# A two-layer graph network on one core: the first transpose of the second attention moved behind the last residual product, and the row buffers and VectorE's work regrouped

**Profiler page.** The page is one execution under the profiler, slowest core; times in us unless marked ns, Lnnn a source line. Parts: engine busy times, 40 slices in busy tenths (PEclk is TensorE's granted clock), DMA queues, the critical chain, the costliest instruction groups (busy, mean ns, idle before and its releaser), DMA issues.

```text
span 1286.3 us, 21106 instructions
## 1 busy us (share of the span) xinstructions
PE 1113.9 (87%) x8043; PEld 928.0 (72%) x8043; DVE 1031.8 (80%) x1739; ACT 651.3 (51%) x1080; POOL 162.4 (13%) x155
## 2 busy tenths in 40 slices
PE   3878747888889887557999999999979999999996
PEld 1334435666666665347999999999969888888885
DVE  7987479999999999988763349999989675358874
ACT  0323588999999997432231026666651322223332
POOL 2000000000000000211431001111150105330111
PEclk9999968999999999688999999999999999999998
DMA  3000220202012020372023541020304103435221
GB/s 130 1 26 37 74 73 37 80 1 81 32 50 81 1 86 13 121 217 80 2 83 119 213 138 48 28 74 1 132 17 165 45 26 111 154 124 188 73 72 46
DMA packets 39859, 98.95 MB, mean 77 GB/s; under 512 B 4467, under 2 KB 17147, under 8 KB 39765
## 3 DMA queue, kind: packets, MB, share of 16 engines
q1 hardware_dynamic: 39766, 97.66, 22.4%
HBM read 70.74 MB, written 26.90 MB: 76 GB/s over the span
## 4 chain that ended last, share of the span: by engine, by line
PE 40%; DVE 38%; issue 13%; ACT 4%; DVEq 2%; DMA 1%; POOL 1%; SPq 0%; POOLq 0%; ACTq 0%
PE psum L879 13%; DVE R L1485 13%; PE psum L961 12%; PE psum L989 8%; DVE R L1473 6%; DVE R L1631 5%; DVE R L1621 4%; PE psum L777 2%; DVE LC L1348 2%; DVE et_lo L1648 1%; PE psum L942 1%; DVE LC L1349 1%; PE psum L677 1%; ACT LC L1095 1%; DVE stats L1493 1%
## 5 line engine op out<-in xcount | busy, mean ns | idle before, releaser
L818 PE MATMUL psum<-ident,R 128*128 128x128 f32 (+3 forms) x1200 | 161.2, 283 | 71.5 <-ACT R L1110 71.1
L818 PEld LDWEIGHTS psum<-ident,R 128*128 128x128 f32 (+3 forms) x1200 | 130.8, 144 | 114.0 <-ACT R L1110 98.7
L1485 DVE CUSTOM_DVE_ANT_0 R<-R,LC 128x1250 f32<-128x1250 f32 x120 | 176.0, 1467 | 0.0
L1110 ACT ACTIVATE R<-R,row_max 128x1250 f32<-128x1250 f32 x120 | 161.1, 1343 | 29.3 <-DVE row_max L1485 27.4
L879 PE MATMUL psum<-w_hi,x1T_hi 128*128 128x256 f32 (+1 forms) x480 | 137.8, 287 | 20.1 <-issue 13.2
L832 PE MATMUL psum<-R 128*64 128x256 f32 (+3 forms) x1200 | 150.1, 390 | 0.3 <-ACT R L1120 0.3
L1120 ACT COPY R<-psum 128x1280 f32<-128x1280 f32 x120 | 143.0, 1192 | 0.6 <-PE psum L818 0.6
L879 PE MATMUL psum<-w_lo,x1T_hi 128*128 128x256 f32 (+1 forms) x480 | 136.8, 285 | 0.0
L879 PE MATMUL psum<-w_hi,x1T_lo 128*128 128x256 f32 (+1 forms) x480 | 136.7, 285 | 0.0
L1918 POOL TENSOR_TENSOR rstd<-rstd,minus_half 128x1 f32<-128x1 f32 (+1 forms) x40 | 38.6, 964 | 743.9 <-DVE rstd L1498 743.9
L1473 DVE SCALAR_TENSOR_TENSOR R<-R 128x1250 f32<-128x1250 f32 x80 | 122.3, 1529 | 1.3 <-DMA R<-rows_spill 1.3
(11 more groups left out here) (219 smaller groups left out, 2649.8 us busy)
## 6 DMA issues: line engine op xcount, KB each, us to landing
R<-rows_spill SPq DMA_DIRECT2D x20, 625.0 KB, 5.3
rowbuf<-rows_spill SPq DMA_DIRECT2D x14, 625.0 KB, 5.3
lc_spill<-LC SPq DMA_DIRECT2D x9, 625.0 KB
LC<-lc_spill SPq DMA_DIRECT2D x9, 625.0 KB, 5.9
res_spill<-colbuf SPq DMA_DIRECT2D x36, 128.0 KB, 1.9
R<-res_spill SPq DMA_DIRECT2D x9, 512.0 KB, 3.6
R<-in_x_dram SPq DMA_DIRECT2D x1, 3456.0 KB
res_spill<-R SPq DMA_DIRECT2D x9, 384.0 KB
```

Of the source, the lines that this page charges most:

```text
L818: last = e.transpose(turn0[r % 2][0:m, s, 0:n_dst], ring[0:n_dst, r % RING0, s * P:s * P + m], ident[0:n_dst, 0:n_dst])
L1110: e.activation(ring[0:m, r % RING0, :], ring[0:m, r % RING0, :], ACT.Exp, bias=row_max[0:m, r % RING:r % RING + 1], scale=-1.0, accum_out= ...
L1485: e.tensor_tensor_reduce(slot, slot, LC[0:m, i, :], 1.0, MIN_CEILING, ALU.add, ALU.min, row_max[0:m, r % RING:r % RING + 1]).then_inc(S.le ...
```

**Old kernel.**

| | before |
|---|---|
| median of 3 runs | 1289.01 us (1287.97 to 1290.13) |
| the profiled execution | 1287.97 us, span 1286.3 us |
| PE busy | 1113.9 us (87%) |
| DVE busy | 1031.8 us (80%) |
| ACT busy | 651.3 us (51%) |
| POOL busy | 162.4 us (13%) |
| mean granted TensorE clock | 0.955 |
| chain that ended last, by engine | PE 40%, DVE 38%, issue 13%, ACT 4% |
| `least2` (L1786 DVE), mean of one of 8 after 1161.2 us | 1460 ns |
| TensorE's waits after 1156 us | one, 0.7 us, before L972, for ACT R L1246 |

**Task.**

```python
def gat_conv(x, edge_index, W, a_src, a_dst, bias, heads, out_ch, concat):
    xl = (x @ W).reshape(n, heads, out_ch)
    alpha_src = jnp.einsum('nhc,hc->nh', xl, a_src)
    alpha_dst = jnp.einsum('nhc,hc->nh', xl, a_dst)
    e = jax.nn.leaky_relu(alpha_src[src] + alpha_dst[dst], 0.2)
    m = jax.ops.segment_max(e, dst, num_segments=n)
    e = jnp.exp(e - m[dst])
    s = jax.ops.segment_sum(e, dst, num_segments=n)
    alpha = e / (s[dst] + 1e-16)
    out = jax.ops.segment_sum(xl[src] * alpha[:, :, None], dst, num_segments=n)
    ...
h1 = h
h = gat_conv(h, edge_index, W2, a_src2, a_dst2, b2, 1, OUT_DIM, False)
h = layer_norm(h, g2, be2)
h = h + (h1 @ Wr2 + br2)
...
x = _layernorm(x + h)
```

**Patch.** Both parts of both `et2` buffers now lie in one row in R1, where three of the `wr2` tiles lie during the residual products. The `base_sb` tiles and `g2_b` now lie in R3, where `h1T` lies during them. On TensorE `turn_exp2(0)` follows `gemm2(19)` instead of preceding it. On ScalarE `split_xl2(9)` precedes `exp2(0)`, and `exp2(1)` precedes `keep_exp2(0)`. On VectorE `add_residual2(9)` follows `add_residual2(8)` directly, ahead of `leaky2(1)`, and `least2(1)`, all of `rest_xl2` and `leaky2(2)` come before `recip2(0)` and `rest_exp2(0)`. In the diff `turn_row2` and the loops ahead of it are only moved in the text, and their order in TensorE's program stays.

```diff
--- before.py
+++ after.py
@@ -253,12 +253,8 @@
         assert 2 * D <= 2 * N and 5 * D <= RING1 * N + D and RING1 * N <= 2 * NT * C1
         y_bufs = [view(R3, 2 * NT * C1 + b * D, [D]) for b in range(2)] + x1_back
         BASE_TILES = 3
-        et2_at = [("R3", 2 * NT * C1 + w2_words + 4 * D + p * NT * P) for p in range(2)]
-        et2_at += [("R1", RING1 * N + p * NT * P) for p in range(2)]
-        base_at = RING1 * N + 2 * NT * P
-        base_sb = [view(R1, base_at + b * D, [D]) for b in range(BASE_TILES)]
-        g2_b = view(R3, 4 * NT * C1 + 2 * HC, [D])
-        assert et2_at[1][1] + NT * P <= 4 * NT * C1 + 2 * HC and base_at + BASE_TILES * D <= RING * N
+        base_sb = [view(R3, 4 * NT * C1 + b * D, [D]) for b in range(BASE_TILES)]
+        g2_b = view(R3, 4 * NT * C1 + BASE_TILES * D, [D])
         turn2 = turn0[0]
         acc2 = [psum[:, 4 + 2 * b:6 + 2 * b, :].rearrange("p a b -> p (a b)")[:, 0:D] for b in range(2)]
         halves = [(0, BANK), (BANK, D - BANK)]
@@ -294,11 +290,11 @@
         xl2_lo = [made2[f"xl2_lo_{i}"][:, 0, :] for i in range(NT)]
         h1T_hi, h1T_lo = ([made2[f"h1T_{part}_{b}"] for b in range(2)] for part in ("hi", "lo"))
         tiles2 = overlay(
-            ctx, *[(f"et2_{part}_1", *et2_at[2 + p], [NT, P]) for p, part in enumerate(("hi", "lo"))],
-            *[(f"xl2_hi_{i}", "R2", i * HC, [1, D]) for i in range(NT)],
-            *[(f"et2_{part}_0", *et2_at[p], [NT, P]) for p, part in enumerate(("hi", "lo"))])
-        et2_hi, et2_lo = ([tiles2[NT + 2 + p], tiles2[p]] for p in range(2))
-        xl2_hi = [tile[:, 0, :] for tile in tiles2[2:NT + 2]]
+            ctx, *[(f"et2_{part}_{b}", "R1", RING1 * N + (2 * b + p) * NT * P, [NT, P])
+                   for b in range(2) for p, part in enumerate(("hi", "lo"))],
+            *[(f"xl2_hi_{i}", "R2", i * HC, [1, D]) for i in range(NT)])
+        et2_hi, et2_lo, xl2_hi = tiles2[0:4:2], tiles2[1:4:2], [tile[:, 0, :] for tile in tiles2[4:]]
+        assert RING1 * N + 4 * NT * P <= RING * N + 2 * NT * H0
 
 
         class S:
@@ -962,6 +958,32 @@
                                             start=(k == 0 and step == 0), stop=(k == KH - 1 and step == 2))
                 last.then_inc(S.gemm2, 1)
 
+            def turn_row2(piece):
+                c, w = pieces[piece]
+                for i in tiles_of(piece):
+                    m = rows[i]
+                    last = e.transpose(banks[piece][0:1, i * P - c:i * P - c + m], att[0:m, i, 0:1], ident[0:m, 0:m])
+                last.then_inc(S.rows_turned, 1)
+
+            turn_exp1(0)
+            for r in range(ROWS1):
+                if r + 1 < ROWS1:
+                    turn_exp1(r + 1)
+                else:
+                    turn_h1(0)
+                use1(r)
+            for v in range(2 * NT):
+                if v + 1 < 2 * NT:
+                    turn_h1(v + 1)
+                gemm2(v)
+                if v == NT + 4:
+                    e.wait_ge(S.dots2, 2 * NT)
+                    turn_row2(0)
+                    turn_row2(1)
+                if v == NT + 5:
+                    turn_row2(2)
+
+
             def turn_exp2(r):
                 n_dst = rows[r]
                 e.wait_ge(S.exp2, r + 1)
@@ -991,35 +1013,8 @@
                                             stop=(s == NT - 1 and step == 2))
                 last.then_inc(S.used2, 1)
 
-            def turn_row2(piece):
-                c, w = pieces[piece]
-                for i in tiles_of(piece):
-                    m = rows[i]
-                    last = e.transpose(banks[piece][0:1, i * P - c:i * P - c + m], att[0:m, i, 0:1], ident[0:m, 0:m])
-                last.then_inc(S.rows_turned, 1)
-
-            turn_exp1(0)
-            for r in range(ROWS1):
-                if r + 1 < ROWS1:
-                    turn_exp1(r + 1)
-                else:
-                    turn_h1(0)
-                use1(r)
-            for v in range(2 * NT):
-                if v + 1 < 2 * NT:
-                    turn_h1(v + 1)
-                else:
-                    e.wait_ge(S.h1T_lo, 2 * NT)
-                    turn_exp2(0)
-                gemm2(v)
-                if v == NT + 4:
-                    e.wait_ge(S.dots2, 2 * NT)
-                    turn_row2(0)
-                    turn_row2(1)
-                if v == NT + 5:
-                    turn_row2(2)
-
-
+            e.wait_ge(S.h1T_lo, 2 * NT)
+            turn_exp2(0)
             for r in range(NT):
                 if r + 1 < NT:
                     turn_exp2(r + 1)
@@ -1323,12 +1318,12 @@
                     keep_row2(2)
                 if v > NT:
                     split_xl2(v - NT - 1)
+            split_xl2(NT - 1)
 
 
             exp2(0)
+            exp2(1)
             keep_exp2(0)
-            split_xl2(NT - 1)
-            exp2(1)
             for r in range(NT + 1):
                 if r + 1 < NT:
                     keep_exp2(r + 1)
@@ -1870,16 +1865,15 @@
                     rest_xl2(v - NT - 4)
             leaky2(0)
             least2(0)
-            add_residual2(NT - 2)
-            rest_xl2(NT - 4)
+            for i in (NT - 2, NT - 1):
+                add_residual2(i)
             leaky2(1)
+            least2(1)
+            for i in range(NT - 4, NT):
+                rest_xl2(i)
+            leaky2(2)
             recip2(0)
             rest_exp2(0)
-            least2(1)
-            for i in range(NT - 3, NT):
-                rest_xl2(i)
-            add_residual2(NT - 1)
-            leaky2(2)
             for r in range(NT):
                 if r + 2 < NT:
                     least2(r + 2)
```

**Outcome.** New time over old: 1.0093, so slower.

| | before | changed |
|---|---|---|
| median of 6 runs each | 1288.89 us (1287.11 to 1291.18) | 1300.60 us (1299.14 to 1303.36) |
| ratio to before, 95% interval | | 1.0093 [1.0078, 1.0108] |
| the profiled execution | 1287.97 us, span 1286.3 us | 1300.0 us, span 1298.3 us |
| mean granted TensorE clock | 0.955 | 0.955 |

The changed kernel is slower by 11.7 us. The page of its profile shows the same work: as many instructions, and busy times that moved by 3 us at most.

A forecast was written before the change was run, and what follows sets the result against it. TensorE, never waiting from 1161.19 us on, was taken to bound the end: 1289.0 us before, plus 9.0 for the first aggregation product's late start and 3.0 for the slow clock, gave 1301.0 us, range 1296.5 to 1303.5.

The forecast's parts named there:

- What bounds the stage: From 1161.19 us to the end of the last aggregation TensorE never waits; delaying the first product delays the end equally.
- The wait on VectorE: Before the first aggregation product: VectorE idles from about 1150 to 1158 us, then runs 10.9 us of work, to 1168.9.
- GpSimd: Between 1150 and 1155 us its slowing of VectorE no longer counts, since VectorE idles then; no time was priced.
- The clock: After TensorE idles from about 1159.3 to 1168.9 us, half speed for some 6 us loses 3.0 us more.
- The sum: Whole run: 1289.0 + 9.0 for the late first aggregation product + 3.0 for the clock = 1301.0 us.
- The addresses: The moved buffers' new addresses change no duration that the prediction could price.
- The rival: Aggregation: VectorE paces later rows, so the late start is not inherited; about 1288.3 us; faster 0.02, same 0.02.
- the first exponentials long ready: At the first transpose, moved behind the last residual product: exp2(0) is long ready by then; no wait was priced.
- the moved transpose as harmless: First transpose of the exponentials, moved behind the last residual product, which then ends near 1158.0 us; no loss was priced.

**Why the prediction was right.**

The main cause of the 11.7 us (1288.89 to 1300.60) is VectorE's new order. The residual addition of the last tile, which must wait for TensorE's last residual product, stands ahead of 9.5 us of work on VectorE (1159.40 to 1168.91), all of it ready but the last subtraction, and it is that last subtraction, behind all the rest, that TensorE needs for its next transpose. With VectorE's order changed alone, the kernel before took 1300.36 us. The changed kernel, with nothing but that addition moved behind the ready work, took 1294.07 us.

Nearly all of the loss lies in one stretch, from the start of the second-last residual pass to the end of the first aggregation product (`use2(0)`, the product of the transposed exponentials with the node features). It took 30.74 us before and 41.99 us after.

- **What bounds the stage.** The prediction said that TensorE never waits once the first aggregation product has begun, so that a late start delays the end by as much. The changed kernel bears it out: from 1140 us to the end TensorE has one wait, 9.5 us before the second transpose, and each later row of destinations takes 11.6 us (1.09 for the transpose and some 10.5 for the product) before and after. Nothing was given back.
- **The wait on VectorE.** It forecast VectorE idling for the last residual product from about 1150 to 1158 us and then a chain of 10.9 us. VectorE idled 7.47 us, up to 1158.44, and the chain took 10.5 us (1158.42 to 1168.91). The estimate was 0.4 us too long, as the durations of the timeline overlap by about 0.1 us where operations follow each other, and the chain of waits counts this only once.
- **GpSimd.** The prediction said that its slowing of VectorE would no longer count. Right: GpSimd's last two additions ran from 1150.26 to 1153.91 us, VectorE was idle from 1150.98, and its operations after the wait had their short times (1.51 us for the leaky step, against 3.09 at 1152 us before the change).
- **The clock.** It forecast that TensorE would restart at half clock and lose 3.0 us. The trace shows the granted clock at 0.50 (1.2 GHz) from 1169.04 to 1174.00 us; with TensorE kept busy through most of its wait, by 64 transposes that nothing reads, the clock stayed at 1.00 (2.4 GHz) and the stretch was 2.7 us shorter, the whole run 2.2 us. "TensorE: Matmul & The Clock Gate" of the Trainium skill ("What's actually happening") has these same two levels, chosen by how busy the engine has been; the trace agrees. The size came from one place in the kernel before, which was no clean case: there the granted clock was at 0.50 through the whole 5.24 us wait (514.46 to 519.70 us), as it had fallen earlier. That the half clock lasted about as long here (0.50 up to 1174.00 us and 0.77 on average in the 2 us behind it) is in part luck, for with the same work on VectorE the slow restart cost 2.7, 2.6 and 2.0 us in three kernels (as changed, with the old addresses, with VectorE's order alone). And at half clock a pair of matmuls took 0.64 us instead of 0.35, less than double.
- **The sum.** A start 9.0 us late and 3.0 us of clock made 12.0 us. The trace has 8.6 us of delay at full clock (29.84 us from the start of the second-last residual pass to the start of the first aggregation product, against 20.15, less 1.09 us by which the transpose was slow) and 2.7 us of clock, together 11.3 us; the medians differ by 11.7.
- **The addresses.** The prediction gave them no price. With the old addresses in the changed kernel the time was 1299.78 us, within the spread of the changed kernel's own runs.
- **The rival.** An end that is not slower needed later rows paced by VectorE, so that its earlier leaky step could pay back. TensorE stayed busy without a gap instead.

Two points of it were loose, though no term of the sum hung on them. The prediction called the first exponentials long ready when the moved transpose wants them. ScalarE did them from 1154.74 to 1156.17 us, behind a copy that waited for GpSimd, and they were ready only 2.1 us ahead of the transpose (before the change they had been done by 1149.43). And it treated the moved transpose as harmless. On the kernel before, that move alone took the time from 1288.12 to 1294.74 us, because VectorE's old order then waits 4.77 us for the late transpose with ready work behind it. In the changed kernel this loss is hidden behind the longer one.

With the residual addition moved back, 5.1 us of the loss remained in the stretch. The trace puts them on the rest of VectorE's new order. VectorE worked from 1151.17 to 1165.07 us without waiting, and the copy of the late first transpose was ready 1.7 us before the subtraction that reads it (1161.92 and 1163.58). But three subtractions, a leaky step and the addition, some 5.1 us by their times in the kernel before, now stood ahead of that subtraction, and the second transpose began 3.6 us later than before; 1.5 us more went to the slow restart. No run with TensorE's old order and this order of VectorE tests this.

**What to carry to other kernels.**

In an engine's program an instruction that waits holds back all ready work behind it, as here for 7.5 us, so place each wait by when its producer ends, and put the work that the bounding engine needs next ahead of everything else. Two reorderings that each open a wait in the same stretch need not add up. Here VectorE's order alone cost 11.8 us of the stretch and TensorE's order alone 6.1, and the whole change 11.3, so taking TensorE's order back from it would have returned nothing. When a wait of several microseconds opens on TensorE, look for a slow restart as well: here it was 2.7 us on top of 8.6 us of delay.

**What the runs showed of the hardware that was not expected.**

A wait of 4.5 us on TensorE was enough for a slow restart, and the fall came after the work had resumed. In the changed kernel with the residual addition moved back, the granted clock was 1.00 for the whole wait and for the first 0.5 us of work (1165.20 to 1165.70 us), and 0.59 on average in the 3.3 us from the end of the wait:

```profile
1160.50:1165.20 4.70, 0.15 (x2) 0.03 (x1) 4.67 (x7) 1.23 (x1) 0.00 (x0) 1.00 0.21 49
1165.20:1168.50 3.30, 3.30 (x15) 3.06 (x16) 3.05 (x6) 1.42 (x2) 0.00 (x0) 0.59 0.92 353
```

So it is not enough to look at the clock inside a wait. A wait of 2.6 us, with TensorE kept busy up to it by the extra transposes, left the clock at 1.00. Nor did the longer wait always cost more. Against the 11.81 us of that kernel, the transpose and the product behind a wait of 4.5 us took 1.55 us more, behind 5.7 us (TensorE's order alone) 1.4, behind 9.5 us (the changed kernel) 2.7, and behind 10.6 us (VectorE's order alone) 2.0.

VectorE and GpSimd took turns rather than sharing, by the times. In the kernel with the residual addition moved back, VectorE's leaky step, which reads two rows from SBUF, took 2.56 us and its least step 2.99 us while GpSimd added two tiles in SBUF, against 1.51 and 1.46 us alone. VectorE's residual addition, which reads one side from PSUM, took its usual 0.96 us although GpSimd's addition began at 1151.42 us, in the middle of it. "SBUF — State Buffer" of the Trainium skill ("SBUF: two separate sides") describes a port pair that either engine holds for a whole instruction, on VectorE's side for operations with two SBUF inputs, among others, when GpSimd's operation reads SBUF. The times agree: the least step ended 1.3 us after GpSimd's second addition (1157.62 and 1156.30), just about its time alone.
